# A convolution block with attention and an expert layer, one core: the first image begins beside a setup taken apart, score banks change places, and two small steps move to GpSimd

## The chip, the core and the metric

The kernel runs on one core of a Trainium2 chip. The metric is device time in microseconds of one execution. The core has TensorE (PE; its weight loads are shown as PEld), VectorE (DVE), ScalarE (ACT), GpSimd (POOL) and SyncE (SP), which here only starts DMAs. The engines run their own instruction streams in order and meet at semaphores. PSUM, which TensorE writes, is used as eight banks of 512 float32 columns.

## The reference

Input x is 8 images of 128 channels and 32 x 32 pixels. Cut to what matters (two layers, four heads of 16 channels, C = 64):

```
x = x + conv_block(layernorm_channels(x))
t = tokens(x);  t = t + experts(layernorm(t));  return image(t)

conv_block:  t = silu(bn(conv1x1(x)));  ys = [t[:, :64], t[:, 64:]]
  for i in range(2):
    z = silu(bn(conv3x3(ys[-1])));  q, k, v = conv1x1(z)
    a = softmax(q . (k + rw + rh) * 16 ** -0.5)        # 1024 x 1024, per head
    ys.append(ys[-1] + silu(bn(conv1x1(a . v))))
  return silu(bn(conv1x1(concat(ys))))

experts:  q = t @ W_q;  per head two similarity rows with 64 keys, the top 16 of each,
  16 x 16 sums, the top 16 of these, softmax of the scores;
  h = gelu(t . down[chosen]) * softmax;   result = h . up[chosen]
```

## The kernel before

**Setup.** SP issues every weight load of the list `LOADS` under one semaphore. VectorE waits for all of them, folds the batch norms into scales and biases (L811 to L824), scales the weights (L825 to L835), adds the position sums `pos` (L836, L837) and releases `nat_ready`. TensorE then transposes 45 weight blocks (L1092, list `TRANSPOSED`), VectorE copies each out of PSUM (L844), TensorE multiplies W_q with the keys (L1098, the fold) and VectorE copies that into `sim_w` (L847). Meanwhile GpSimd sets constants (L450 to L462). Only then does TensorE enter the loop over ticks. SP loads X of image 0 at its first tick, behind all of `LOADS`.

**Ticks.** Every engine runs the same loop over ticks `g`. Image `i` is at its tick `o = g - 64 i`, from -72 to 231, so several images are under way at once. Tables say which step stands at which tick: `OPEN` (mean, variance, normalisation, 1x1 convolution cv1), `CHAIN` (3x3 convolution, query and key, V), 32 ticks of scores for each of two layers (`START`), 32 of attention (`ATTEND`, 20 ticks later), `CLOSE`, and the expert part in eight tiles of eight ticks. In the steady stretch one layer of one image has a score step and one an attention step in each tick.

**Row maxima.** A softmax row has 1024 scores in two halves. For each head and group of 128 rows, TensorE computes the difference of the halves (L1139, bank `MX[1]`) from `Kd`, ScalarE takes its positive part into `above` (L680), TensorE computes the plain scores of the first half (L1143, bank `MX[0]`), and VectorE adds the two and reduces to the row maximum `mx` (L941). L1143 waits until the last maximum has been taken, since it has one bank:

```python
if pair >= 1:
    pe.wait_ge(mx_done, pair)
pe.matmul(PS[:, MX[0], :], Qs[l][0:SPLIT_ROWS, h, q0:q0 + 128], Ks[l][0:SPLIT_ROWS, h, 0:HALF], ...)
```

After 16 maxima VectorE negates them and splits them into two bfloat16 parts (`negated_parts`, L948, L953, L955, L957). One tick later TensorE turns the parts (L1151), ScalarE copies them, and SP writes them as two more rows of `Qs`. Attention then needs no subtraction: TensorE computes the shifted scores, two per tick, alternating between the banks `ST` (L1164), ScalarE takes the exp into `P` (L672), and every second tick TensorE weighs V with it (L1175).

**Parts.** After the query-key step (L1227, L992, result `F`), ScalarE and GpSimd split F into three bfloat16 parts (L701, L546, L705, L554), VectorE takes the difference of its halves (`difference`, L999, result `Fd`), which is split alike (L711, L559, L715, L566). SP writes the parts to memory and reads them back stacked into `Qs`, `Ks`, `Kd`.

Of the kernel before, what the change touches and what calls it, by code (L numbers as in the profile page):

```python
# [5 lines left out]
HC = 64  # L6
# [17 lines left out]
GEN, FFN, MX, ST, CH, PV = 0, 1, (2, 3), (4, 5), 6, 7  # L24
# [13 lines left out]
def build(nc, x, cv1_w, cv1_bn, cv2_w, cv2_bn, m_cv1_w, m_cv1_bn, m_qkv_w, m_rw, m_rh, m_cv2_w,  # L38
# [6 lines left out]
    with ctx:  # L45
# [18 lines left out]
        nat_cv1, nat_cv2 = F[:, 0:128], F[:, 128:384]  # L64
        nat_qk = F[:, 384:640].rearrange("p (l a c) -> p l a c", l=LAYERS, a=2)
        nat_v = F[0:HC, 640:896].rearrange("p (l a c) -> p l a c", l=LAYERS, a=2)
        raw_m2 = F[0:HC, 896:1024].rearrange("p (l c) -> p l c", l=LAYERS)
        R1 = sb("R1", [128, PX])
        nat_m2 = R1[0:HC, 0:256].rearrange("p (l h c) -> p l h c", l=LAYERS, h=HEADS)
        nat_down = R1[0:NC, 256:384]  # L70
        raw_rw = R1[:, 384:448].rearrange("p (l w) -> p l w", l=LAYERS)
        raw_rh = R1[:, 448:512].rearrange("p (l w) -> p l w", l=LAYERS)
        nat_cv2b = R1[:, 512:512 + HC + 1]
# [53 lines left out]
        nrest = sb("nrest", [128, 16])  # L127
# [8 lines left out]
        TC = [sb(f"TC{i}", [128, PX]) for i in range(2)]  # L136
        rstd2 = [sb(f"rstd2{i}", [128, TILES]) for i in range(2)]
# [26 lines left out]
        loaded = ctx.enter_context(nc.semaphore("loaded"))  # L164
# [11 lines left out]
        names = """x_in mean_ready xc_ready sq_ready var_ready veps_ready rstd_ready rbc_ready xn_ready cv1_ready  # L176
# [9 lines left out]
        (x_in, mean_ready, xc_ready, sq_ready, var_ready, veps_ready, rstd_ready, rbc_ready, xn_ready,  # L186
# [18 lines left out]
        def half_of(ap, half):  # L205
# [3 lines left out]
        TRANSPOSED = [(cv1_t[:, 0:64], nat_cv1[64:128, :], 128, 64), (cv1_t[:, 64:128], nat_cv1[0:64, :], 128, 64),  # L209
                      (cv2_a[0:64, :], nat_cv2[:, 64:128], 64, 128), (cv2_a[64:128, :], nat_cv2[:, 0:64], 64, 128),  # L210
                      (cv2_b[:, :], nat_cv2b[:, :], 65, 128), (cv2_c[:, :], nat_cv2[:, 192:256], 64, 128),
                      (cv1_bias[:, 0:64], bias_parts[64:128, 0, :], 3, 64),
                      (cv1_bias[:, 64:128], bias_parts[0:64, 0, :], 3, 64)]
        for l in range(LAYERS):
            TRANSPOSED += [(conv_pairs[:, l, dy, :], nat_conv[:, l, 3 * dy:3 * dy + 2, :].rearrange("p t n -> p (t n)"),
                            128, HC) for dy in range(3)]
            TRANSPOSED += [(conv_rest[:, l, dy, :], nat_conv[:, l, 3 * dy + 2, :], HC, HC) for dy in range(3)]
            TRANSPOSED.append((conv_bias[:, l, :], bias_parts[0:HC, 2 + l, :], 3, HC))
            TRANSPOSED += [(qk_t[:, l, :], nat_qk[:, l, :, :].rearrange("p a c -> p (a c)"), 128, 128),
                           (v_t[:, l, :], nat_v[:, l, :, :].rearrange("p a c -> p (a c)"), 128, HC),  # L220
                           (m2_t[:, l, :], nat_m2[:, l, :, :].rearrange("p h c -> p (h c)"), 128, HC)]
        for m in range(8):
            TRANSPOSED.append((wq_t[:, m, :], nat_wq[:, 128 * m:128 * m + 128], 128, 128))
            TRANSPOSED.append((keys_t[:, m, :], nat_keys[:, m // 4, 2 * (m % 4):2 * (m % 4) + 2, :]
                               .rearrange("p h c -> p (h c)"), 128, KEYS))
        TRANSPOSED.append((down_t[:, :], nat_down[:, :], 128, NC))
        NTR = len(TRANSPOSED)

        def tr_bank(n, rows, cols, at=0):
            return PS[at:at + rows, n % 8, 0:cols]  # L230

        LOADS = [(nat_cv1[:, :], cv1_w.rearrange("o i a b -> o (i a b)")),
                 (nat_cv2[:, :], cv2_w.rearrange("o i a b -> o (i a b)")),
                 (bn_cols[:, 0, :], cv1_bn.rearrange("s c -> c s")), (bn_cols[:, 1, :], cv2_bn.rearrange("s c -> c s")),
                 (nat_wq[:, :], W_q)]
        for l in range(LAYERS):
            LOADS += [(raw_conv[:, l, :], m_cv1_w[l].rearrange("o i a b -> o (i a b)")),
                      (bn_cols[0:64, 2 + l, :], m_cv1_bn[l].rearrange("s c -> c s")),
                      (bn_cols[0:64, 4 + l, :], m_cv2_bn[l].rearrange("s c -> c s")),
                      (raw_m2[:, l, :], m_cv2_w[l].rearrange("o i a b -> o (i a b)")),  # L240
                      (raw_rw[64:128, l, :], m_rw[l].rearrange("a h d b w -> (a h d b) w")),
                      (raw_rh[64:128, l, :], m_rh[l].rearrange("a h d w b -> (a h d b) w"))]
            for a in range(2):
                LOADS += [(nat_qk[:, l, a, :], m_qkv_w[l, 0:128].rearrange("o i a b -> o (i a b)")),
                          (nat_v[:, l, a, :], m_qkv_w[l, 128:192].rearrange("o i a b -> o (i a b)"))]
# [89 lines left out]
        def chain_before_t(i):  # L335

            return RANK[1, i - 2] if i > 1 else RANK[0, 0]
# [1006 lines left out]
```

## Time and profile before

| what | us |
|---|---|
| three runs | 1849.67, 1859.92, 1858.01 |
| median | 1858.01 |
| profiled execution, its own time | 1849.89 |
| its span, first to last instruction | 1848.1 |

The profile is of one execution. Its span is 1.8 us shorter than its time. In a row of the timeline stand the start in us, the duration, the engine, the line, the operation, what is written and read, and in brackets how long the engine was idle before and what ended that. Neighbours of one kind are merged and counted (x2).

### The profile page before, as it was taken

The page shows a single profiled execution, that of the slowest core. Times are in us where ns is not written, and L with a number is a line of the kernel's source. Part 1 is how long each engine was busy: PE and PEld are TensorE (multiplying, and loading weights), DVE is VectorE, ACT ScalarE, POOL GpSimd, SP SyncE. Part 2 cuts the span into 40 slices and gives each one's busy share as a digit, 9 for nine tenths or more (in the row PEclk, how much of TensorE's full clock was granted, in tenths as well). Part 3 has the DMA queues.
Part 4 walks back from the last instruction along what each step waited for, and adds up shares of the span by engine and source line. Part 5 has one row for each costly group of instructions (what it writes and reads, how often), then busy time and mean ns, then how long its engine had stood idle before and what let it go on. Part 6 is the DMA issues. An engine that isn't in the chain of part 4 may idle for free. (4 is left out here: it accounts for less than half of the span.)

```text
span 1848.1 us, 28841 instructions
## 1 busy us (share of the span) xinstructions
PE 1503.2 (81%) x6366; PEld 493.4 (27%) x6366; DVE 1338.5 (72%) x8828; ACT 1139.9 (62%) x2203; POOL 596.2 (32%) x1074
## 2 busy tenths in 40 slices
PE   1748889999989998999898999899988897678432
PEld 0312222223222323233223322332223222222110
DVE  3224143435898879888978888888888888888886
ACT  0026637876686768766867777777777865366221
POOL 3010120221244324433424343434333325323443
PEclk9957969999999999989999999999999999679655
DMA  1040223413041304130221204030403002100000
GB/s 46 18 75 18 49 56 61 79 48 47 16 79 54 44 25 80 51 47 25 53 54 44 46 32 81 29 61 27 74 28 44 10 27 56 21 24 7 6 1 12
DMA packets 49317, 76.34 MB, mean 41 GB/s; under 512 B 12436, under 2 KB 22264, under 8 KB 49144
## 3 DMA queue, kind: packets, MB, share of 16 engines
q1 hardware_dynamic: 49144, 74.51, 19.8%
q14 instruction: 122, 1.00, 0.2%
q8 instruction: 51, 0.84, 0.2%
HBM read 45.64 MB, written 24.12 MB: 38 GB/s over the span
## 5 line engine op out<-in xcount | busy, mean ns | idle before, releaser
L672 ACT ACTIVATE P<-PS 128x512 f32<-128x512 f32 x1024 | 557.2, 602 | 70.9 <-PE PS L1164 66.6
L941 DVE CUSTOM_DVE_ANT_0 above<-PS,above 128x512 f32<-128x512 f32 x512 | 350.5, 685 | 281.9 <-ACT above L680 265.2
L680 ACT ACTIVATE above<-PS 128x512 f32<-128x512 f32 x512 | 308.1, 602 | 307.6 <-PE PS L1139 305.4
L1164 PE MATMUL PS<-Qs,Ks 98*128 98x512 bf16 x1024 | 325.0, 396 | 15.8 <-ACT P L672 10.5
L1143 PE MATMUL PS<-Ks,Qs 96*128 96x512 bf16 x512 | 214.5, 419 | 111.2 <-DVE mx L941 110.0
L1175 PE MATMUL PS<-P,vt 128*32 128x512 f32 x2048 | 292.7, 646 | 2.9 <-ACT P L672 2.9
L1139 PE MATMUL PS<-Kd,Qs 96*128 96x512 bf16 x512 | 214.9, 420 | 31.1 <-ACT above L680 15.0
L1109 PE MATMUL PS<-sim_w,TC 128*128 128x512 f32 x256 | 159.9, 709 | 66.3 <-ACT sim L633 65.4
L868 DVE MATCH_REPLACE8 simr<-srt,sim 128x64 f32<-128x64 f32 x1024 | 200.4, 208 | 0.2 <-issue 0.2
L470 POOL TENSOR_TENSOR shf<-srt 128x256 f32<-128x256 f32 x64 | 39.2, 613 | 429.4 <-DVE srt L874 429.4
L1164 PEld LDWEIGHTS PS<-Qs,Ks 98*128 98x128 bf16 x1024 | 100.3, 101 | 156.8 <-ACT P L672 48.6
L874 DVE MAX8 srt<-simr 128x8 f32<-128x64 f32 x1024 | 135.8, 210 | 0.4
L859 DVE MAX8 srt<-sim 128x8 f32<-128x64 f32 x1024 | 135.7, 209 | 0.5 <-ACT sim L633 0.5
L1139 PEld LDWEIGHTS PS<-Kd,Qs 96*128 96x128 bf16 x512 | 51.7, 101 | 283.5 <-issue 171.6
L479 POOL TENSOR_TENSOR cand<-shf 128x64 f32<-128x64 f32 (+5 forms) x448 | 115.0, 294 | 5.0
L1143 PEld LDWEIGHTS PS<-Ks,Qs 96*128 96x128 bf16 x512 | 51.0, 100 | 240.2 <-DVE mx L941 214.9
L908 DVE MATCH_REPLACE8 candr<-top,candr 128x50 f32<-128x50 f32 x512 | 92.9, 195 | 0.0
L892 DVE MATCH_REPLACE8 candr<-top,cand 128x50 f32<-128x50 f32 x512 | 92.8, 194 | 0.0
L493 POOL TENSOR_TENSOR wts<-wts,rden 128x400 f32<-128x400 f32 x64 | 57.0, 890 | 99.5 <-DVE rden L918 98.6
L633 ACT ACTIVATE sim<-PS 128x512 f32<-128x512 f32 x128 | 76.7, 599 | 16.9 <-PE PS L1109 16.9
L487 POOL TENSOR_TENSOR wts<-e_all,e_rest 128x400 f32<-128x400 f32 x64 | 66.0, 1031 | 54.3 <-ACT e_rest L646 54.3
L868 DVE MATCH_VALUE_LOAD simr<-srt,sim 128x8 f32 x1024 | 81.8, 80 | 0.0
(173 smaller groups left out, 2039.2 us busy)
## 6 DMA issues: line engine op xcount, KB each, us to landing
part_scratch<-parts SPq DMA_DIRECT2D x48, 256.0 KB, 2.0
Qs<-part_scratch SPq DMA_DIRECT2D x96, 128.0 KB, 5.0
Ks<-part_scratch SPq DMA_DIRECT2D x96, 128.0 KB, 5.9
Kd<-difference_scratch SPq DMA_DIRECT2D x96, 64.0 KB, 7.7
Y<-Y SPq DMA_DIRECT2D x32, 136.0 KB, 2.3
X<-in_x SPq DMA_DIRECT2D x8, 512.0 KB, 7.6
t_scratch<-F SPq DMA_DIRECT2D x8, 512.0 KB, 3.2
T_res<-t_scratch SPq DMA_DIRECT2D x8, 512.0 KB, 3.7
```

What stands on the lines that cost most here:

```text
L479: last = pool.tensor_tensor(to, a, b2, ALU.add)
L672: act.activation(P[:, done % 2, h, :], PS[:, ST[n % 2], :], ACT.Exp, scale=float(HD) ** -0.5).then_inc(p_ready, 1)
L680: act.activation(above[pair % 2][:, :], PS[:, MX[1], :], ACT.Relu).then_inc(above_ready, 1)
L859: last = dve.max(srt[:, t % 2, r, 0:8], sim[:, t % 2, r, :])
L868: last = dve.match_replace(simr[:, r, :], srt[:, t % 2, r, 0:8], sim[:, t % 2, r, :], LOW)
L874: last = dve.max(srt[:, t % 2, r, 8:16], simr[:, r, :])
L941: dve.tensor_tensor_reduce(out=above[pair % 2][:, :], in0=PS[:, MX[0], :], in1=above[pair % 2][:, :], scale=1.0, scalar=LEAST, op0=ALU.add ...
L1109: pe.matmul(PS[:, FFN, :], TC[i % 2][:, 128 * t:128 * t + 128], sim_w[:, half * HALF:(half + 1) * HALF], start=True, stop=True).then_inc(s ...
L1139: pe.matmul(PS[:, MX[1], :], Qs[l][0:SPLIT_ROWS, h, q0:q0 + 128], Kd[l][:, h, :], start=True, stop=True).then_inc(md_ready, 1)
L1143: pe.matmul(PS[:, MX[0], :], Qs[l][0:SPLIT_ROWS, h, q0:q0 + 128], Ks[l][0:SPLIT_ROWS, h, 0:HALF], start=True, stop=True).then_inc(ma_ready, 1)
L1164: pe.matmul(PS[:, ST[n % 2], :], Ks[l][:, h, 128 * c:128 * c + 128], half_of(Qs[l][:, h, :], half), start=True, stop=True).then_inc(st_rea ...
L1175: last = pe.matmul(PS[32 * h:32 * h + 32, PV, :], vt[l][:, c, h, :], P[:, done % 2, h, :], start=(c == 0), stop=(c == TILES - 1))
```

## The change

Setup is taken apart. X of image 0 is loaded first, in halves with a semaphore each. The batch-norm loads go to ScalarE's queue; SP's list is split into loads that image 0 needs first and the rest. VectorE folds the batch norms as soon as their loads are in and enters the tick loop; the scaling of the first weights, the first 13 transposes, the scaling of the rest, the other 32 transposes and the fold are steps at ticks -50, -27, -16 and -15. The transposes use seven banks, without `CH`. GpSimd sets the constants that are needed first, then the rest at tick -50, and makes `pos`. The raw weights lie in `TC` instead of `F` and `R1`.

The banks of the scores change places. The difference score keeps bank 3 (`DIF`). The plain scores and the even shifted scores alternate between banks 2 and 4 (`TURN`), so that in each tick one has the one and the other the other. The odd shifted scores have bank 5 (`SECOND`).

`negated_parts`, in three instructions instead of four, and `difference` move from VectorE to GpSimd.

```diff
-GEN, FFN, MX, ST, CH, PV = 0, 1, (2, 3), (4, 5), 6, 7
+GEN, FFN, DIF, TURN, SECOND, CH, PV = 0, 1, 3, (2, 4), 5, 6, 7
...
+        TURN_FIRST, SET_CONSTANTS, SET_POS, PREPARE_REST, TURN_REST, FOLD = -50, -50, (-33, -32), -27, -16, -15
...
+        def pairs_before(g):
+
+            return sum(max(0, min(32, g - T_IMG * i - START[l])) for l, i in ATT)
+
+        def shifted_before(g):
+
+            return sum(max(0, min(32, g - T_IMG * i - START[l] - ATTEND)) for l, i in ATT)
...
         @block.sync
         def _(sp):
-            for to, of in LOADS:
-                sp.dma_start(to, of).then_inc(loaded, 16)
+            for half in range(2):
+                sp.dma_start(half_of(X, half), half_of(x[0], half)).then_inc((x0_in, x1_in)[half], 16)
+            for to, of in FIRST_LOADS:
+                sp.dma_start(to, of).then_inc(first_loaded, 16)
+            for to, of in REST_LOADS:
+                sp.dma_start(to, of).then_inc(rest_loaded, 16)
...
+            def set_constants():
+                for l in range(LAYERS):
+                    link(pool.memset(vt[l][:, :, :, :], 1.0))
+                    link(pool.memset(Ks[l][96:QK_ROWS, :, :], 1.0))
+                link(pool.memset(y_res[HC:HC + 1, :], 1.0))
+                for y in (Y0[1], Y1):
+                    link(pool.memset(y[:, :, :], 0.0))
+                pool.tensor_copy(identb[:, :], ident[:, :]).then_inc(const_ready, 1)
+                pool.wait_ge(const_ready, 3)
+
+            def set_pos(l):
+                pool.wait_ge(nat_ready, 1)
+                if l == 0:
+                    pool.wait_ge(first_loaded, 16 * len(FIRST_LOADS))
+                else:
+                    pool.wait_ge(rest_loaded, 16 * len(REST_LOADS))
+                pool.tensor_tensor(grid(pos[:, l, :]), raw_rw[:, l, :].unsqueeze(1).to_broadcast([128, IMG, IMG]),
+                                   raw_rh[:, l, :].unsqueeze(2).to_broadcast([128, IMG, IMG]), ALU.add).then_inc(pos_ready, 1)
...
+            def negated_parts(a, half):
+                q = 2 * a + half
+                pool.wait_ge(mx_done, 16 * q + 16)
+                if q > 1:
+                    pool.wait_ge(nt_ready, q - 1)
+                of = mx[:, half, :, :].rearrange("p i h -> p (i h)")
+                pool.tensor_tensor(nparts[:, half, :, 0], minus[:, :], of, ALU.mult).then_inc(nmax_ready, 1)
+                pool.tensor_tensor(nmax[:, :], minus[:, :], of, ALU.mult).then_inc(nmax_ready, 1)
+                pool.wait_ge(nmax_ready, 2 * q + 2)
+                pool.tensor_tensor(nparts[:, half, :, 1], nmax[:, :], nparts[:, half, :, 0],
+                                   ALU.subtract).then_inc(nb_ready, 1)
+
+            def difference(k):
+                pool.wait_ge(f_ready, 2 * k + 2)
+                if k > 0:
+                    pool.wait_ge(d3_ready, k)
+                pool.tensor_tensor(Fd[:, :], half_of(F, 1), half_of(F, 0), ALU.subtract).then_inc(fd_ready, 1)
...
         @block.scalar
         def _(act):
+            for to, of in BN_LOADS:
+                act.dma_start(to, of).then_inc(bn_loaded, 16)
...
-                    act.activation(P[:, done % 2, h, :], PS[:, ST[n % 2], :], ACT.Exp,
+                    act.activation(P[:, done % 2, h, :], PS[:, SECOND if h % 2 else TURN[1 - part], :], ACT.Exp,
...
-            dve.wait_ge(loaded, 16 * len(LOADS))
+            dve.wait_ge(bn_loaded, 16 * len(BN_LOADS))
...
+            def prepare_first():
+                dve.wait_ge(first_loaded, 16 * len(FIRST_LOADS))
+                link(dve.tensor_scalar(nat_cv1[:, :], nat_cv1[:, :], bn_half[:, 0:1], None, ALU.mult))
+                scale_conv(0)
+                dve.engine_nop().then_inc(nat_ready, 1)
...
-                dve.tensor_tensor_reduce(out=above[pair % 2][:, :], in0=PS[:, MX[0], :], in1=above[pair % 2][:, :],
+                if n % 16 == 0 and a > 0:
+                    dve.wait_ge(nb_ready, 2 * (a - 1) + half + 1)
+                dve.tensor_tensor_reduce(out=above[pair % 2][:, :], in0=PS[:, TURN[n % 2], :], in1=above[pair % 2][:, :],
...
-                pe.matmul(PS[:, MX[1], :], Qs[l][0:SPLIT_ROWS, h, q0:q0 + 128], Kd[l][:, h, :],
+                pe.matmul(PS[:, DIF, :], Qs[l][0:SPLIT_ROWS, h, q0:q0 + 128], Kd[l][:, h, :],
                           start=True, stop=True).then_inc(md_ready, 1)
-                if pair >= 1:
-                    pe.wait_ge(mx_done, pair)
-                pe.matmul(PS[:, MX[0], :], Qs[l][0:SPLIT_ROWS, h, q0:q0 + 128], Ks[l][0:SPLIT_ROWS, h, 0:HALF],
+                if pair >= 2:
+                    pe.wait_ge(mx_done, pair - 1)
+                if shifted_before(g):
+                    pe.wait_ge(p_ready, 2 * shifted_before(g) - 1)
+                pe.matmul(PS[:, TURN[n % 2], :], Qs[l][0:SPLIT_ROWS, h, q0:q0 + 128], Ks[l][0:SPLIT_ROWS, h, 0:HALF],
                           start=True, stop=True).then_inc(ma_ready, 1)
...
                 if n >= 2:
-                    pe.wait_ge(p_ready, n - 1)
-                pe.matmul(PS[:, ST[n % 2], :], Ks[l][:, h, 128 * c:128 * c + 128], half_of(Qs[l][:, h, :], half),
+                    pe.wait_ge(p_ready, n - 1 if n % 2 or n < 4 else n - 3)
+                if n % 2 == 0 and pairs_before(g):
+                    pe.wait_ge(mx_done, pairs_before(g))
+                pe.matmul(PS[:, SECOND if n % 2 else TURN[1 - n // 2 % 2], :], Ks[l][:, h, 128 * c:128 * c + 128], half_of(Qs[l][:, h, :], half),
...
             for g in range(FIRST_TICK, END_TICK):
+                if g == TURN_FIRST:
+                    turn(FIRST_TURNED, 0, 1)
+                if g == TURN_REST:
+                    turn(REST_TURNED, len(FIRST_TURNED), 2)
+                if g == FOLD:
+                    fold()
+                if g == 0:
+                    pe.wait_ge(sim_w_ready, 1)
+                    pe.wait_ge(const_ready, 3)
```

## Rows read from the trace of the kernel before

**Rows 1.** The page: span; DMA issues (count, size, us to landing).

```profile
span 1848.1 us, 28841 instructions
...
X<-in_x SPq DMA_DIRECT2D x8, 512.0 KB, 7.6
```

**Rows 2.** Timeline, setup, 0 to 59 us.

```profile
3.84 1.33 SPq L347 DMA_DIRECT2D bn_cols<-in_L_conv_m_cv_bn  x2
...
28.26 0.17 DVE L811 TENSOR_SCALAR bn_eps<-bn_cols 128x6 f32<-128x6 f32 x1 [27.00 <-DMA up_w<-in_L_ffn_up_embed]
...
31.19 0.29 DVE L825 TENSOR_SCALAR F<-F,bn_half 128x128 f32<-128x128 f32 x1
...
32.32 1.23 DVE L830 TENSOR_SCALAR late<-P,bn_half 64x576 f32<-64x576 f32 x1
...
40.72 1.34 PE L1092 MATMUL PS<-ident,F 64*128 64x64 f32 x5 [40.72 <-DVEq L840]
...
57.09 2.08 PE L1261 MATMUL PS<-X,mean_w 128*128 128x512 f32 x2 [1.39 <-DVE sim_w L847]
```

**Rows 3.** Timeline, image 0 up to its first scores.

```profile
67.45 1.66 POOL L571 TENSOR_TENSOR rstd<-veps,power 128x8 f32<-128x8 f32 x1 [51.10 <-DVE veps L1026]
...
81.83 0.60 PE L1217 MATMUL PS<-ones,conv_bias 3*64 3x512 bf16 x1 [2.17 <-POOL Y L576]
...
101.22 0.69 DVE L999 TENSOR_TENSOR Fd<-F 128x512 f32<-128x512 f32 x1
...
109.39 0.38 ACT L724 ACTIVATE vt<-PS 128x256 f32<-128x256 f32 x1 [2.05 <-PE PS L1231]
...
124.01 0.61 PE L1139 MATMUL PS<-Kd,Qs 96*128 96x512 bf16 x1 [14.65 <-DMA Kd<-difference_scratch]
```

**Rows 4.** Stretch 900 to 1100: length; busy us of PE, PEld, DVE, ACT, POOL; clock; DMA.

```profile
900.00:1100.00 200.00, 180.13 (x801) 58.30 (x801) 170.47 (x1136) 147.88 (x287) 77.04 (x138) 0.94 0.24 49
```

**Rows 5.** Waits, whole span: who waited for whom, us, times, longest.

```profile
DVE above L941 <- ACT above L680: 265.2, 211, 23.5
...
PE PS L1143 <- DVE mx L941: 110.0, 160, 2.1
...
PEld PS L1164 <- ACT P L672: 48.6, 78, 1.3
```

**Rows 6.** Timeline around 1006 us: row maximum, plain score, shifted score, two ticks on.

```profile
1005.39 0.68 DVE L941 CUSTOM_DVE_ANT_0 above<-PS,above 128x512 f32<-128x512 f32 x1
...
1006.14 0.39 PE L1143 MATMUL PS<-Ks,Qs 96*128 96x512 bf16 x1 [1.29 <-DVE mx L941]
1006.37 0.60 PE L1164 MATMUL PS<-Qs,Ks 98*128 98x512 bf16 x2
...
1010.90 0.69 DVE L941 CUSTOM_DVE_ANT_0 above<-PS,above 128x512 f32<-128x512 f32 x1 [0.67 <-ACT above L680]
```

**Rows 7.** Timeline, GpSimd's constants, the first after `power` and the last.

```profile
1.96 0.95 POOL L456 MEMSET vt<- 128x1024 f32 x1
...
16.06 0.29 POOL L462 CAST identb<-ident 128x128 bf16<-128x128 f32 x1
```

**Rows 8.** Groups by line: count | busy us, mean ns | idle before.

```profile
L546 POOL TENSOR_TENSOR R<-F,parts 128x512 f32<-128x512 f32 x32 | 37.0, 1156 | 100.5 <-ACT parts L701 100.5
...
L999 DVE TENSOR_TENSOR Fd<-F 128x512 f32<-128x512 f32 x16 | 21.1, 1320 | 0.1
...
L502 POOL TENSOR_TENSOR ws<-w 128x50 f32<-128x50 f32 x64 | 17.6, 274 | 5.0
...
L957 DVE CAST nparts<-nrest 128x16 bf16<-128x16 f32 x32 | 10.0, 312 | 1.1
...
L948 DVE TENSOR_SCALAR nmax<-mx 128x16 f32<-128x16 f32 x32 | 6.1, 190 | 0.2
```

**Rows 9.** Timeline at 898 to 901 us: a difference, and the plain score after it.

```profile
898.33 1.83 DVE L999 TENSOR_TENSOR Fd<-F 128x512 f32<-128x512 f32 x1
...
900.82 0.39 PE L1143 MATMUL PS<-Ks,Qs 96*128 96x512 bf16 x1 [1.27 <-DVE mx L941]
```

More of the change, by code:

```diff
@@ L126, in build @@
         nmax = sb("nmax", [128, 16])
[L127 removed]
+        minus = sb("minus", [128, 16])
         nparts = sb("nparts", [128, 2, 16, 2], bf16)
@@ L222, in build @@
[L222 to L235, printed above, removed]
@@ L387, in load_x @@
             def load_x(i):
-                if i > 0:
-                    sp.wait_ge(xc_ready, 2 * i)
-                sp.dma_start(X[:, :], x[i]).then_inc(x_in, 16)
+                sp.wait_ge(xc_ready, 2 * i)
+                for half in range(2):
+                    sp.dma_start(half_of(X, half), half_of(x[i], half)).then_inc((x0_in, x1_in)[half], 16)
             def move_t(i):
@@ L604, in _ @@
                             third_part(CHAIN[l][o - 2][1], k)
+                        if o == QK_END[l] + 2:
+                            difference(k)
                         if o == QK_END[l] + 3:
@@ new lines, in take_turned, with take_fold @@
+            def take_turned(turned, n0):
+                for n, (to, of, rows, cols, at0) in enumerate(turned, n0):
+                    dve.wait_ge(tr_ready, n + 1)
+                    dve.tensor_copy(to, turned_bank(n, rows, cols, at0)).then_inc(tr_copied, 1)
+            def take_fold():
+                dve.wait_ge(fold_ready, 1)
+                for r in range(2):
+                    last = dve.tensor_copy(sim_w[:, :].rearrange("p (a m r k) -> p r a m k", a=2, r=2, k=KEYS)[:, r],
+                                           PS[:, 2 * r:2 * r + 2, 0:256].rearrange("p a (m k) -> p a m k", k=KEYS))
+                last.then_inc(sim_w_ready, 1)
@@ L1154, in max_rows, with shifted @@
                 last.then_inc(nt_ready, 1)
-            def shifted(l, a, half, m):
+            def shifted(l, a, half, m, g):
                 c, h = m // HEADS, m % HEADS
@@ L1291, in _ @@
                             half, c, part = attend_at(rel)
-                            shifted(l, a, half, 4 * c + 2 * part)
-                            shifted(l, a, half, 4 * c + 2 * part + 1)
+                            shifted(l, a, half, 4 * c + 2 * part, g)
+                            shifted(l, a, half, 4 * c + 2 * part + 1, g)
                             if weigh_at(rel):
```

232 lines of the change are left out of this document (118 added, 114 removed).

## The prediction

> **What bounds the kernel now.** I read the page first for the span [rows 1]. The kernel has no single bound: a long opening before image 0 reaches its scores, a steady stretch, and a tail in which the last image's expert part runs alone. So I read each with its own view.
>
> The opening is read from the timeline of 0 to 125 us. VectorE waits until 28.26 us for the last of the setup loads, folds the batch norms, scales the weights, and TensorE starts its first transpose at 40.72 and its first matmul of image 0 at 57.09 [rows 2]. Nothing of an image runs before that, although its operand X needs no weight. From there image 0 goes through one serial chain until its first scores at 124.01 [rows 3]. During all of it the engines are mostly idle, so whatever is taken off this chain moves everything behind it.
>
> The steady stretch is read from the busy times of 900 to 1100 us: TensorE is at 180 of 200 us and VectorE at 170 of 200, at a granted clock of 0.94 [rows 4]. Both are nearly full, and the list of waits shows them stopping each other. TensorE stands at the plain-score matmul L1143 for `mx` 160 times, 110.0 us in all, and VectorE's row maximum L941 waits for ScalarE's positive part 211 times, 265.2 us [rows 5]. The timeline around 1006 us shows one such exchange: a row maximum that starts at 1005.39 holds L1143 until 1006.14 after 1.29 us of idle, the next shifted matmul goes at 1006.37, and the lateness comes back to VectorE as 0.67 us of idle at 1010.90 [rows 6]. So the time goes round a loop between VectorE and TensorE, and a microsecond taken from VectorE's late stretches, or from the way back, shortens the loop.
>
> **Part 1, the opening.** Image 0's X is now loaded first, in halves, and its mean no longer waits for a weight. What decides when it can go on is VectorE's queue: the batch-norm folding stands ahead of the first subtraction. The six small loads of it are now issued by ScalarE. Two such issues take 1.33 us [rows 2], so six take 4.0, from about 0.7 us on. A whole X load lands in 7.6 us [rows 1], which I take as the upper bound of the landing; the lower bound is nothing. So the folding starts between 4.7 and 12.3 us. It takes 31.19 - 28.26 = 2.9 us [rows 2], and ends between 7.6 and 15.2. The mean's matmul takes 2.08 us [rows 2] and needs half an X, 0.7 + 3.8 us, so it is done by then. I take 11 us for the subtraction, nearer the low end, since these loads are tiny. It was about 59.2 (57.09 + 2.08): minus 48.2 us, bounds 44 and 51.6.
>
> Two things come into that chain. The first 13 transposes of 45 now stand in TensorE's and VectorE's queues between the variance and the normalisation. VectorE scales cv1 and one conv weight, 0.29 + 1.23 us [rows 2]; the transposes by count are 13 of 77 matmuls in the 16.4 us from 40.72 to 57.09, about 2.8 us; together 4.5 with the gaps. The power on GpSimd, 1.66 us [rows 3], runs beside them, so 3 us show. Bounds: 0, and 4.6 with 13/45 of the 16.4 us. The second is `difference`, which moves into GpSimd's queue behind the two third parts: 1.16 us there [rows 8] instead of 0.69 beside them [rows 3], and ScalarE's first rounding now waits for it. I add 1.5, bounds 0.5 and 2.3.
>
> Costed at nothing, with cover: the remaining constants take GpSimd about 13 of the 14.4 us from 1.96 to 16.35 [rows 7], now after the power at some 20.8 us; they end near 34, and the copy of the first half into Y0, due at some 32, waits 2 us, but the convolution needs both halves and the second comes after 35 (81.83, the first convolution matmul [rows 3], less 45, is 36.8). Without that cover the 13 us would stand on the chain. The remaining weights are scaled under the convolution matmuls, which with the query-key step fill 19 us up to 101.22 [rows 3]. The other 32 transposes, the fold and the copy out of it, under 13 us, go after the query-key matmuls, while the parts travel through memory; V now comes after them, but before it ended at 109.39 + 0.38, 14 us ahead of the first score [rows 3]. The position sums, 2 x 1024 columns on GpSimd, or four times 1.16 = 4.6 us, fall in the convolution too. SP still issues every large load in one list; the last landed by 28.26 [rows 2] and is first wanted after 36.
>
> Sum of part 1: -48.2 + 3 + 1.5 = **-44 us**, bounds -37 and -51.
>
> **Part 2, the banks.** TensorE's plain score of a tick now writes the bank that the tick before did not use for it, so it waits for the maximum before last, and for the first exp of the last tick. The wait for the last maximum goes to the first shifted matmul, behind the plain score. It is not removed: it moves by one matmul. What a stop gains is one such matmul, 1006.37 - 1006.14 = 0.23 us [rows 6]. Over 160 stops [rows 5] that is 37 us, the upper bound; the lower is 0. What was queued behind L1143 (shifted matmuls, the weighing, the next difference score) moves up by that 0.23, and ScalarE's positive part and VectorE with it, but only where VectorE then has nothing else to do; where it is itself behind, the loop has no use for it. I take half: **-18 us**.
>
> **Part 3, VectorE's load.** The split of the maxima leaves VectorE: 32 times four instructions. The first costs 6.1 us in all, the last 10.0 [rows 8], the two between about the first's: 28 us. `difference` costs 21.1 us in 16 [rows 8]. Sum 49 us. Does all of it count? At 898.33 a difference takes 1.83 us and L1143 then waits 1.27 us [rows 9], so there it counts nearly whole; the splits stand in ticks in which VectorE also does long groups of the top-16 search. VectorE is not idle in 85% of the stretch [rows 4]; some of the gain will end in a new wait for ScalarE. I take three quarters, **-37 us**; bounds -10 and -49.
>
> [...] A difference takes 0.69 us at 101.22 and 1.83 at 898.33 with equal operands [rows 3, 9], and the mean is 1.32. [...] By VectorE's own 0.69 alone the 16 would be 11 us and not 21.1, and the sum 7 us less; I go by the measured total, because waiting holds VectorE's queue as much as work does.
>
> **Part 4, what GpSimd does to others.** It now makes three small instructions per split. The smallest two-input row is 0.274 us [rows 8], so 0.82 a split, 26 us over 32 if TensorE stood for each at L1151; it needs the parts one tick after the last maximum. GpSimd stands in order, and waits for `mx` with its candidates queued behind. Bounds 0 and 26; since two ticks lie between the row maxima of 1005.39 and 1010.90 [rows 6], a tick is some 2.8 us, which leaves 0.82 much room: I take **+3**.
>
> **Sum.** -44 - 18 - 37 + 3 = -96 us. The profiled execution took 1849.9 us with its span of 1848.1; that gives 1754. The median of the three runs, 1858.0, lies 8 us above the profiled time, and the lowest, 1849.7, at it; I add 6: **1760 us**.
>
> **The rivals.**
> Only the opening pays (0.15): the wait moves one matmul down, and what VectorE gives up turns into waiting for the positive part; for it speaks that VectorE already waits 265 us for ScalarE [rows 5]. Time 1849.9 - 44 + 6 = 1812.
> The opening pays half (0.12): a cover above fails, above all the 13 us of constants or the late V, and some 20 us come back: 1780.
> GpSimd holds what it took over (0.07): every split stops TensorE for 0.82 us and every difference shows with 1.16: 26 + 18 = 44 us given back, some 1801. Against it speaks the tick of 2.8 us. The Trainium skill, "GPSIMD Engine Reference", section "Engine selection", advises against two-input elementwise work on GpSimd as about twice slower than VectorE; by twice the first split instruction's 0.19, three would be 1.1 us and the splits 36 us. The row of 1.16 on GpSimd against a mean of 1.32 on VectorE [rows 8] does not show the factor here.
> Slower (0.04): the plain score now waits for an exp of the tick before. ScalarE does that exp after the positive part, and if it ends after TensorE comes to L1143, every tick pays. TensorE's weight loads wait for exps at L1164 78 times, 48.6 us [rows 5]. With 81 us from parts 1 and 3, it decides from 81 / 512 = 0.16 us a tick; at 0.3 us a tick the time would be 1849.9 - 81 + 154 + 6 = 1929.
> The forecast itself has 0.62.
>
> **Range and chances.** Of the values taken, the bounds lie 7, 19, 12 and 3 us below and 7, 18, 27 and 23 above; added as squares that is 24 and 40, so the forecast's own range is 1736 to 1800. To leave out no more than 2 in 10, I widen it to 1730 and 1808, which takes in the half opening and GpSimd's case. About 0.5% (9 us) is what a measurement of this kernel can tell from no change. Faster by more: all cases but the last, 0.94; within it 0.02; slower 0.04.
>
> **What would show it.** First mean matmul before 10 us, first scores at 78 to 86 instead of 124. L1143 hardly waiting for `mx`, and L1164 waiting for it instead, for some 60 us in all or less. Row maxima in the same order with VectorE's wait for the positive part shrunk a little, not grown by 49 us. L1151 waiting for GpSimd under 5 us in all. The steady image period, the distance of equal instructions, down by some 4%. If the first scores come after 95, part 1 is wrong; if the period is unchanged, parts 2 and 3 are.

## The result, and the profile after

| | us |
|---|---|
| changed kernel, median of 4 runs | 1805.86 (1794.17 to 1809.77) |
| kernel before, median of 4 runs on the same chip | 1853.84 (1843.62 to 1859.92) |
| ratio, with 95% interval | 0.9725 [0.9687, 0.9764] |
| profiled execution after, time and span | 1809.12 and 1807.3 |

Ratios here and below are of undisturbed runs alone: one run of e4, of 1815.3 us, stands in its median of 1810.0 us and not in its ratio.

Faster by 48 us where 98 was forecast (1760 against 1858). The time lies inside the range of 1730 to 1808, at its upper edge. So the direction held, and half of the size did not.

Which half? First the timeline of the changed kernel from 0 to 79 us, image 0 up to its first score; it answers to [rows 2, 3].

```profile
3.90 2.08 PE L1333 MATMUL PS<-X,mean_w 128*128 128x512 f32 x2 [3.90 <-DMA X<-in_x]
...
10.88 0.69 DVE L1086 TENSOR_TENSOR xc<-X,PS 128x512 f32<-128x512 f32 x1
...
33.15 0.29 POOL L493 CAST identb<-ident 128x128 bf16<-128x128 f32 x1
33.50 0.61 POOL L635 COPY Y<-F 64x512 f32<-64x512 f32 x1
...
34.34 0.67 POOL L635 COPY Y<-F 64x512 f32<-64x512 f32 x1 [0.23 <-DVE F L1101]
...
34.58 4.22 DVE L911 COPY TC<-TC 128x64 f32<-128x64 f32 x1
34.99 3.76 POOL L502 TENSOR_TENSOR pos<-TC 128x1024 f32<-128x1024 f32 x2
...
69.10 0.38 ACT L794 ACTIVATE vt<-PS 128x256 f32<-128x256 f32 x1 [2.06 <-PE PS L1302]
...
78.28 0.58 PE L1206 MATMUL PS<-Kd,Qs 96*128 96x512 bf16 x1 [9.22 <-DMA Kd<-difference_scratch]
```

VectorE's first subtraction starts at 10.88 (forecast: 11), the constants end at 33.44 (34), V is finished at 69.48 (69.10 + 0.38) and the first score waits for `Kd`, not for V, until 78.28. Before, it started at 124.01: 45.7 us earlier. Part 1 came as written.

The list of waits of the changed kernel over the whole span (who waited for whom: us, times, longest) answers to [rows 5].

```profile
DVE above L1023 <- ACT above L749: 290.7, 252, 13.4
...
PE PS L1235 <- DVE mx L1023: 36.4, 71, 2.0
...
ACT d_parts L780 <- POOL Fd L584: 27.2, 11, 4.0
PE PS L1263 <- POOL recs L591: 26.1, 17, 5.1
PE PS L1212 <- ACT P L741: 21.4, 70, 1.6
...
ACT d_parts L784 <- POOL Fd L618: 8.0, 9, 1.3
PEld PS L1220 <- POOL nparts L577: 3.5, 5, 0.8
PE PS L1212 <- DVE mx L1023: 3.1, 4, 1.2
```

The plain score (L1143, now L1212) waits for `mx` 3.1 us instead of 110.0, and the first shifted matmul (L1235) has 36.4 in its place: part 2 acts as described. The difference score (L1206), which keeps its one bank, waits for ScalarE 31.0 us instead of 15.0. But three lines were not foreseen. ScalarE waits 35.2 us (L780 and L784) for the difference on GpSimd, against 6.9 before. TensorE waits 26.1 us for `recs`, the spread of the softmax reciprocals, which GpSimd makes in the same queue, against 12.0 before. And VectorE's wait for ScalarE's positive part rose from 265.2 to 290.7 us, although VectorE has less to do; the forecast had it shrink a little.

The stretch from 900 to 1100 us of the changed kernel, columns as in [rows 4]:

```profile
900.00:1100.00 200.00, 182.68 (x822) 59.48 (x822) 165.34 (x1126) 146.41 (x288) 82.06 (x153) 0.97 0.25 53
```

VectorE has fallen from 170.5 to 165.3 us of 200, and 822 matmuls ran where 801 had, 2.6% more; the forecast wanted a period shorter by 4%. Longer stretches measure it better, cut where the first row maximum of a layer of an image starts: image 0 alone, the next stretch while the images join, and the seven layer steps after them. The kernel before, then the changed one:

```profile
125.40:241.60 116.20, 97.34 (x380) 28.19 (x382) 33.90 (x90) 61.79 (x115) 13.23 (x13) 0.82 0.19 40
241.60:472.00 230.40, 210.39 (x932) 65.83 (x928) 109.65 (x384) 157.61 (x305) 38.44 (x42) 0.92 0.28 54
472.00:1143.80 671.80, 613.12 (x2750) 201.40 (x2748) 570.87 (x3829) 493.31 (x961) 253.07 (x461) 0.95 0.24 49
```

```profile
79.60:207.30 127.70, 109.84 (x380) 30.54 (x382) 31.54 (x80) 61.97 (x115) 15.74 (x20) 0.71 0.19 36
207.30:444.70 237.40, 220.25 (x932) 68.76 (x928) 103.51 (x361) 157.91 (x305) 45.38 (x63) 0.89 0.28 53
444.70:1101.80 657.10, 601.87 (x2744) 198.15 (x2744) 548.42 (x3761) 490.05 (x960) 269.01 (x510) 0.97 0.25 50
```

The steady stretch is 14.7 us shorter (2.2%), while the two before it lost 18.5 us together, at granted clocks of 0.71 and 0.89 instead of 0.82 and 0.92. What is left to the end is about the same, 704.3 and 705.5 us.

### The profile page after: what moved, and what is told of

Its sections match the earlier page's. It is cut to its first block and busy times, and to the rows that moved or that the text cites. A ratio compares the mean times of both kernels' runs of the same rounds, so it can differ in the third digit from the quotient of the medians.

```text
span 1807.3 us, 29870 instructions
## 1 busy us (share of the span) xinstructions
PE 1519.1 (84%) x6366; PEld 496.1 (27%) x6366; DVE 1295.0 (72%) x8682; ACT 1136.3 (63%) x2203; POOL 636.7 (35%) x1189
## 5 line engine op out<-in xcount | busy, mean ns | idle before, releaser
L1023 DVE CUSTOM_DVE_ANT_0 above<-PS,above 128x512 f32<-128x512 f32 x512 | 355.0, 693 | 303.9 <-ACT above L749 290.7
L1235 PE MATMUL PS<-Qs,Ks 98*128 98x512 bf16 x1024 | 320.4, 393 | 54.5 <-DVE mx L1023 36.4
L1206 PE MATMUL PS<-Kd,Qs 96*128 96x512 bf16 x512 | 214.1, 418 | 42.2 <-ACT above L749 31.0
L1212 PE MATMUL PS<-Ks,Qs 96*128 96x512 bf16 x512 | 211.4, 413 | 25.5 <-ACT P L741 21.4
L1235 PEld LDWEIGHTS PS<-Qs,Ks 98*128 98x128 bf16 x1024 | 90.7, 99 | 228.7 <-issue 82.9
L1206 PEld LDWEIGHTS PS<-Kd,Qs 96*128 96x128 bf16 x512 | 51.8, 101 | 310.7 <-issue 177.8
L948 DVE MATCH_VALUE_LOAD simr<-srt,sim 128x8 f32 x1024 | 100.1, 98 | 0.0
L1176 PEld LDWEIGHTS PS<-sim_w,TC 128*128 128x128 f32 x256 | 43.4, 210 | 148.7 <-issue 148.3
```

The lines of the kernel that those rows point to most:

```text
L948: last = dve.match_replace(simr[:, r, :], srt[:, t % 2, r, 0:8], sim[:, t % 2, r, :], LOW)
L1023: dve.tensor_tensor_reduce(out=above[pair % 2][:, :], in0=PS[:, TURN[n % 2], :], in1=above[pair % 2][:, :], scale=1.0, scalar=LEAST, op0=A ...
L1176: pe.matmul(PS[:, FFN, :], TC[i % 2][:, 128 * t:128 * t + 128], sim_w[:, half * HALF:(half + 1) * HALF], start=True, stop=True).then_inc(s ...
L1206: pe.matmul(PS[:, DIF, :], Qs[l][0:SPLIT_ROWS, h, q0:q0 + 128], Kd[l][:, h, :], start=True, stop=True).then_inc(md_ready, 1)
L1212: pe.matmul(PS[:, TURN[n % 2], :], Qs[l][0:SPLIT_ROWS, h, q0:q0 + 128], Ks[l][0:SPLIT_ROWS, h, 0:HALF], start=True, stop=True).then_inc(ma ...
L1235: pe.matmul(PS[:, SECOND if n % 2 else TURN[1 - n // 2 % 2], :], Ks[l][:, h, 128 * c:128 * c + 128], half_of(Qs[l][:, h, :], half), start= ...
```

## Experiments

Differences below are differences of two ratios times 1850 us, so that each kernel is compared through its own runs of the kernel before. The four batches ran on four chips.

| kernel | difference on | split on | banks | median, us | ratio to before |
|---|---|---|---|---|---|
| e1_opening | VectorE | VectorE | old | 1807.7 | 0.9760 [0.971, 0.981] |
| e2_banks | VectorE | VectorE | new | 1786.6 | 0.9666 [0.9611, 0.9722] |
| e3_moves | GpSimd | GpSimd | old | 1823.9 | 0.9861 [0.9807, 0.9914] |
| e4_full (the changed kernel) | GpSimd | GpSimd | new | 1810.0 | 0.9756 [0.9686, 0.9825] |
| e5_split | VectorE | GpSimd | new | 1784.1 | 0.9646 [0.9603, 0.9689] |
| e6_diff | GpSimd | VectorE | new | 1820.9 | 0.9818 [0.9789, 0.9847] |
| e7_banks_again | VectorE | VectorE | new | 1794.2 | 0.9682 [0.9647, 0.9717] |
| e8_full_again | GpSimd | GpSimd | new | 1805.8 | 0.9742 [0.9697, 0.9788] |
| e9_early | GpSimd, 1 tick earlier | GpSimd | new | 1797.7 | 0.9689 [0.9656, 0.9721] |
| e10_ask_later | GpSimd, parts 1 tick later | GpSimd | new | 1788.3 | 0.9653 [0.9624, 0.9682] |
| e11_idle | VectorE, an idle copy of it on GpSimd | GpSimd | new | 1805.4 | 0.9723 [0.9691, 0.9754] |
| e12_slack | GpSimd, earlier, second part later | GpSimd | new | 1787.8 | 0.9635 [0.9598, 0.9672] |

### First batch: the parts of the change, one at a time

Theories of this batch: A, the opening is everything, the other parts cancel at about nothing; B, banks and moves gain what was predicted and the opening costs the next stretch some 20 us; C, one of banks and moves gains some 15 us and the other loses as much.

**e1_opening.** The opening alone; banks, split and difference as before.

```diff
-GEN, FFN, DIF, TURN, SECOND, CH, PV = 0, 1, 3, (2, 4), 5, 6, 7
+GEN, FFN, MX, ST, CH, PV = 0, 1, (2, 3), (4, 5), 6, 7
...
-                pool.tensor_tensor(Fd[:, :], half_of(F, 1), half_of(F, 0), ALU.subtract).then_inc(fd_ready, 1)
+                dve.tensor_tensor(Fd[:, :], half_of(F, 1), half_of(F, 0), ALU.subtract).then_inc(fd_ready, 1)
...
```

> The opening alone: banks, split and difference as before. Theory A (the opening is all of the gain; banks and moves are worth nothing in sum, and the 19 us lost between the first score of image 0 and chain 4 come from TensorE's clock, which may fall either way in any run): 40 to 48 us below the kernel before, ramp loss anywhere from 0 to 20 us. Rival B (banks and moves gain as predicted, and the opening itself costs the ramp some 20 us): 20 to 30 us below before. Rival C (one of banks and moves gains some 15 us and the other loses as much): as A here, told apart by the next two.

**e2_banks.** e1 with the new banks.

```diff
-GEN, FFN, MX, ST, CH, PV = 0, 1, (2, 3), (4, 5), 6, 7
+GEN, FFN, DIF, TURN, SECOND, CH, PV = 0, 1, 3, (2, 4), 5, 6, 7
...
```

> Opening and banks, with the split and the difference on VectorE. A: within 6 us of the opening alone; waits of L1143's kind for the maximum before last gone, replaced by waits for an exp and at the shifted matmul of about the same sum. B: 10 to 20 us below the opening alone. C: more than 8 us off the opening alone to one side.

**e3_moves.** e1 with split and difference on GpSimd, old banks.

```diff
-                dve.tensor_tensor(Fd[:, :], half_of(F, 1), half_of(F, 0), ALU.subtract).then_inc(fd_ready, 1)
+                pool.tensor_tensor(Fd[:, :], half_of(F, 1), half_of(F, 0), ALU.subtract).then_inc(fd_ready, 1)
...
```

> Opening and both moves to GpSimd, banks as before. A: within 6 us of the opening alone, VectorE's busy time 40 us less and its waiting for the positive part up by most of that. B: 25 to 40 us below the opening alone. C: more than 8 us off the opening alone, to the other side than the banks.

**e4_full.** The changed kernel again, no edit.

> The changed kernel once more, for a second trace on the same chip as the other three. A: the opening to the first score as in the first trace (78 to 80 us) and the tail equal; the time between first score and chain 4 differs by several us from the first trace, and by about half of the difference in time at half clock. If the ramp comes out as before (365 us, half clock as long as in the first trace within 5 us), the loss in the ramp belongs to the change and not to chance.

Measured: the opening is worth 44 us ((1 - 0.976) x 1850), the banks another 17, and the two moves to GpSimd cost 19 over the old banks (e3 against e1) and 17 over the new ones (e4 against e2). The runs of e1, e2 and e3 do not overlap (1802 to 1812, 1784 to 1800 and 1820 to 1833 us). Those of e4 spread from 1788 to 1815, so its own price is the least certain of these. That is theory C, with the moves as the losers.

e4 was also to say whether the changed kernel always loses 18.5 us in the two stretches behind its opening. It does not. Its profiled execution took 1788.0 us; these two stretches together, and then the steady one:

```profile
79.90:428.10 348.20, 314.11 (x1310) 96.59 (x1310) 135.04 (x441) 219.45 (x420) 61.09 (x83) 0.87 0.25 49
428.10:1085.20 657.10, 602.11 (x2744) 198.17 (x2744) 548.33 (x3761) 490.13 (x960) 269.04 (x510) 0.97 0.25 50
```

The two stretches take 348.2 us against 365.1 in the first trace and 346.6 before, and the steady stretch is as long as in the first trace.

### Second batch: which of the two moves

Theories: A, the difference costs, because ScalarE stands in order for it; B, the split costs, because GpSimd stands in order for the last row maximum; C, neither, only the clock of a run.

**e5_split.** The changed kernel with `difference` on VectorE.

```diff
-                pool.tensor_tensor(Fd[:, :], half_of(F, 1), half_of(F, 0), ALU.subtract).then_inc(fd_ready, 1)
+                dve.tensor_tensor(Fd[:, :], half_of(F, 1), half_of(F, 0), ALU.subtract).then_inc(fd_ready, 1)
...
```

> The changed kernel with `difference` back on VectorE: opening, banks and the split of the row maxima on GpSimd. Theory A (the difference on GpSimd costs, because ScalarE's first part of it stands in order in front of positive parts and exponentials, and waits longer for the 1262 ns subtraction than for VectorE's 898): the time comes near that of opening and banks alone, 1784 to 1792, and ScalarE's 27 us of waits for Fd go to under 10. Theory B (the split on GpSimd costs, because GpSimd waits in order for the last of sixteen row maxima, 112 us over the run, while the spread of the reciprocals and the ranking's work stand behind it): 1796 to 1812, with TensorE's wait for the spread still at 20 us or more. Theory C (with the new banks neither costs; only the clock of the run decides): 1785 to 1812, scattered as the changed kernel's own runs, and no order between the four kernels of this batch.

**e6_diff.** The changed kernel with the split on VectorE.

```diff
-                pool.tensor_tensor(nparts[:, half, :, 0], minus[:, :], of, ALU.mult).then_inc(nmax_ready, 1)
+                dve.tensor_scalar(nmax[:, :], mx[:, half, :, :].rearrange("p i h -> p (i h)"), -1.0, None,
+                                  ALU.mult).then_inc(nmax_ready, 1)
...
```

> The changed kernel with the split of the row maxima back on VectorE: opening, banks and `difference` on GpSimd. Theory A (the difference costs): 1796 to 1810, ScalarE's waits for Fd at about 27 us, TensorE's wait for the spread back near 12 us. Theory B (the split costs): 1784 to 1792, the same as opening and banks alone. Theory C (neither): scattered between 1785 and 1812 as the changed kernel's own runs.

**e7_banks_again** and **e8_full_again** are e2 and the changed kernel without an edit.

> Opening and banks alone a second time, beside the other three. Theories A and B: 1784 to 1795 again, at least 10 us under the changed kernel's median of the same chip. Theory C: within 8 us of the changed kernel's median.

> The changed kernel a third time, beside the other three. Theories A and B: a median of 1798 to 1812, above opening and banks alone by 10 us or more. Theory C: within 8 us of opening and banks alone; the run that ends early has the higher granted clock in either kernel.

Measured: the difference on GpSimd costs 25 us alone (e6 against e7) and 18 beside the split (e8 against e5), with intervals that do not touch. The split gains 7 alone (e5 against e7), where the intervals overlap, and 14 beside the difference (e8 against e6), where they just do not. Theory A, then, but e6 came 11 us above A's range, and the wait for the spread did not go back to 12 us (23.6). The waits of e7, e5 and e6 over the whole span:

```profile
DVE above L998 <- ACT above L726: 260.2, 233, 11.5
...
PE PS L1262 <- POOL recs L572: 13.5, 12, 4.2
...
ACT d_parts L761 <- POOL Fd L599: 7.8, 5, 3.5
```

```profile
DVE above L1015 <- ACT above L741: 269.9, 236, 11.9
...
ACT d_parts L776 <- POOL Fd L612: 7.3, 4, 3.5
```

```profile
DVE above L1006 <- ACT above L734: 298.8, 250, 14.2
...
ACT d_parts L765 <- POOL Fd L571: 27.3, 11, 4.1
PE PS L1262 <- POOL recs L578: 23.6, 17, 4.1
...
ACT d_parts L769 <- POOL Fd L605: 8.2, 9, 1.3
```

With the difference on GpSimd alone, ScalarE waits 35.5 us for `Fd` instead of 7.8, the wait for `recs` grows by 10, and VectorE's wait for the positive part by 39, more than the 19 us by which VectorE's busy time fell (1336.9 to 1318.2).

One such place in the timeline of the changed kernel (the profiled run of the result), at 935 to 940 us:

```profile
934.96 0.40 POOL L539 TENSOR_TENSOR w<-w 128x100 f32<-128x100 f32 x1
...
935.67 1.15 POOL L613 TENSOR_TENSOR parts<-R,parts 128x512 bf16<-128x512 f32 x1
...
936.78 1.26 POOL L584 TENSOR_TENSOR Fd<-F 128x512 f32<-128x512 f32 x1
937.98 0.61 POOL L591 COPY recs<-rec 128x512 f32<-128x512 f32 x1
938.08 0.63 ACT L780 ACTIVATE d_parts<-Fd 128x512 bf16<-128x512 f32 x1 [2.84 <-POOL Fd L584]
...
938.65 0.66 PE L1263 MATMUL PS<-ident,recs 128*128 128x128 f32 x4 [2.10 <-POOL recs L591]
...
939.33 0.69 DVE L1023 CUSTOM_DVE_ANT_0 above<-PS,above 128x512 f32<-128x512 f32 x1 [1.97 <-ACT above L749]
```

and the same place in e5, where VectorE makes `Fd`:

```profile
913.99 1.07 DVE L1060 TENSOR_TENSOR Fd<-F 128x512 f32<-128x512 f32 x1
...
917.24 1.16 POOL L607 TENSOR_TENSOR parts<-R,parts 128x512 bf16<-128x512 f32 x1
...
917.37 0.63 ACT L772 ACTIVATE d_parts<-Fd 128x512 bf16<-128x512 f32 x1
...
918.34 0.61 POOL L585 COPY recs<-rec 128x512 f32<-128x512 f32 x1
```

In e5 `Fd` is finished 2.3 us before ScalarE asks, since VectorE needs nothing but F for it. On GpSimd the subtraction stands behind the weights of the ranking (L539 is their end) and behind the third part L613, which needs ScalarE's second part. Measured from the start of that third part it starts 1.1 us behind, where VectorE started 3.3 us ahead. ScalarE stands idle for 2.84 us, then TensorE for 2.10 at the spread, and VectorE for 1.97 at the next row maximum. One late subtraction stops three engines. Its duration is not the matter: it takes 1.26 us on GpSimd, and on VectorE 1.27 on average in e5 (the expectation of e5 names 898 ns).

### Third batch: lateness, or GpSimd's busy time

Theories: A1, the cost is that `Fd` is late for ScalarE; A2, it is GpSimd's busy time, or its reading beside VectorE, wherever it stands.

**e9_early.** `difference` on GpSimd ahead of the third part of the second half.

```diff
-                        if o == QK_END[l] + 2:
+                        if o == QK_END[l] + 1:
                             difference(k)
```

> The changed kernel with `difference` still on GpSimd, but one tick earlier in its order, ahead of the third part of the second half, for which GpSimd waits for ScalarE. Theory A1 (the difference costs because it begins 6 to 8 us behind F's last half, where VectorE began 1 to 3 us behind it, and ScalarE stands in order for it): ScalarE's 27 us of waits for Fd fall under 10, TensorE's wait for the spread falls toward 13 us, and the time is 1778 to 1792, that of opening, banks and split (1784). Theory A2 (GpSimd's busy time or its reading beside VectorE is the cost, wherever it stands): 1798 to 1815, as the changed kernel.

**e10_ask_later.** ScalarE's parts of the difference, and GpSimd's steps between them, one tick later.

```diff
...
-                        if o == QK_END[l] + 3:
+                        if o == QK_END[l] + 4:
                             difference_first(k)
-                        if o == QK_END[l] + 4:
+                        if o == QK_END[l] + 5:
                             difference_second(k)
```

> The changed kernel with ScalarE's two difference parts and GpSimd's remainder and third part of the difference one tick later, `difference` itself where the change put it. Theory A1: ScalarE meets a finished Fd more often, its waits for it fall from 27 us to under 12, and the time is 1780 to 1798. Theory A2: 1798 to 1815. A third reading, that the parts of the difference are themselves due early (transposes or score weights wait for them): slower than the changed kernel, over 1812, with a new wait behind the parts.

**e11_idle.** e5 with a subtraction that nobody reads in the place of the change's.

```diff
+                pool.tensor_tensor(idle[:, :], half_of(pos[:, 0, :], 1), half_of(pos[:, 0, :], 0),
+                                   ALU.subtract).then_inc(idle_done, 1)
...
```

> Opening, banks and split, with `difference` on VectorE, and in GpSimd's order, where the change put it, a subtraction of the same size (128x512) into a buffer that nobody reads. Theory A1: nothing waits for it, so 1780 to 1796, near the 1784 of the same kernel without it. Theory A2: GpSimd's extra 16 x 1.26 us and its reading beside VectorE cost what they cost in the change: 1798 to 1815.

Measured: e10 came in A1's range (1788.3). e9 (1797.7) fell between the two, just below A2's. e11 (1805.4) fell where A2 put it and not where A1 did. The waits of ScalarE for the difference say why; e9, e10 and e11 in turn, over the whole span:

```profile
ACT d_parts L784 <- POOL Fd L618: 18.8, 10, 3.5
...
ACT d_parts L780 <- POOL Fd L584: 4.2, 4, 1.7
```

```profile
ACT d_parts L780 <- POOL Fd L584: 10.3, 9, 2.8
...
ACT d_parts L784 <- POOL Fd L618: 1.9, 3, 1.3
```

```profile
ACT d_parts L787 <- POOL Fd L621: 23.6, 16, 4.7
```

A1 was too narrow. In e9 the first link is no longer late, but now the second one is: the remainder L618 comes, in every second chain, behind the third part that `difference` now stands ahead of. In e11 nobody reads the idle subtraction, but it stands in order ahead of that remainder, and ScalarE waits 23.6 us for it instead of 7.3. So the wait moves along the chain of links between GpSimd and ScalarE. e11 costs 14 us against e5, and the intervals do not touch, but it alone cannot part the wait from the busy time.

### The last run: GpSimd keeps the work, ScalarE does not wait

**e12_slack.** `difference` one tick earlier as in e9, and only the second part of it later.

```diff
-                        if o == QK_END[l] + 2:
+                        if o == QK_END[l] + 1:
                             difference(k)
...
-                        if o == QK_END[l] + 4:
+                        if o == QK_END[l] + 5:
                             difference_second(k)
...
-                        if o == QK_END[l] + 4:
+                        if o == QK_END[l] + 5:
                             difference_third(k)
```

> The changed kernel with `difference` one tick earlier in GpSimd's order, and ScalarE's second difference part with GpSimd's third part of the difference one tick later. Theory A3 (what costs is ScalarE's wait, in order, for whichever link of the difference GpSimd has made late; over the kernels with the split so far 9, 12, 23, 24 and 35 us of such waits went with medians of 1784, 1788, 1798, 1805 and 1806): the waits fall to 10 us or less, and the time is 1776 to 1790. Theory B3 (GpSimd's longer busy time itself costs, and asking later only helped by chance): 1796 to 1810, with TensorE's wait for the spread of the reciprocals, 26 us where the difference is on GpSimd against 13 where it is not, as what remains.

Its waits:

```profile
DVE above L1023 <- ACT above L749: 280.9, 243, 13.9
...
PE PS L1263 <- POOL recs L591: 26.1, 17, 5.1
...
ACT d_parts L780 <- POOL Fd L584: 4.2, 4, 1.7
...
ACT d_parts L784 <- POOL Fd L618: 1.6, 1, 1.6
```

Measured: 1787.8 us, ratio 0.9635 [0.9598, 0.9672], 20 us under the changed kernel of e8 by the ratios, and faster than both kernels of this case. ScalarE's wait is 5.8 us, while GpSimd does all that it does in the change and the 26 us at `recs` are still there. That is what theory A3 says (ScalarE's wait, in order, for the late links is what the change paid), and not B3 (GpSimd's busy time; 1796 to 1810 us). e10, which only lets ScalarE ask a tick later, gains 16 against e8. What GpSimd's busy time and the wait at `recs` still cost is at most what VectorE's relief from the difference gives, since e12 stands level with e5; those two were not parted. Set against the ratios, the wait of the kernels with the new banks and the split goes with the time: 5.8 us (0.9635), 7.3 (0.9646), 12.2 (0.9653), 23.0 (0.9689), 23.6 (0.9723), 35.2 (0.9742). From e5 to e8 27.9 us of wait go with 18 us of time, about two thirds.

Two things limit this. The first is the place: the profiled executions do not show the price where the waits were read. In the steady stretch of the changed kernel ScalarE waits 12.8 us for the difference, and the stretch takes 657.1, 657.1 and 653.8 us (result, e4, e8). In e5 and e12 it waits nothing there, and the stretch takes no less; e5, then e12:

```profile
424.00:1081.00 657.00, 606.09 (x2744) 198.41 (x2744) 557.34 (x3768) 490.80 (x960) 261.64 (x503) 0.97 0.25 50
433.30:1094.00 660.70, 605.76 (x2740) 197.57 (x2736) 549.16 (x3762) 490.45 (x959) 269.28 (x510) 0.97 0.25 50
```

With the split on VectorE it does show, 672.1 us in e6 against 662.2 in e7. But the three traces of the changed kernel all have 35.2 us of this wait, though their executions took 1809.1, 1788.0 and 1797.1 us. The second is the granted clock of the runs, 0.881 to 0.897 in e8, 0.886 to 0.897 in e5 and 0.893 to 0.899 in e12. At 0.897 one run each took 1793.1 us in e8, 1784.4 in e12 and 1780.3 in e5. By these single runs the difference costs 13 us and the slack gives back 9. So the medians show that the late links cost time. In which stage, and how much of it comes with the clock, stays open; whether the waits lower the clock was not tested.

## Why the prediction was right in one half and wrong in the other

**Part 1, -44 us: right.** e1 measured 44. Its links came as worked out: the first subtraction at 10.88 us, the copy into Y0 of the first half held up by the constants until 33.50 but the second, at 34.34, on time, V hidden. The 13 us of constants and the late V, on which the rival "the opening pays half" hung, stayed under their covers. In the trace the first subtraction came 48.4 us earlier (59.27 before), and the chain behind it grew by 2.7 us where 4.5 had been added. That e1's gain is the forecast's to the microsecond is partly chance, since the interval is some 9 us to either side.

**Part 2, -18 us: right.** e2 against e1 gives 17, and e7 against e1 14, each with more than 10 us to either side. The stops at the plain score went from 110.0 us to 3.1, the new ones at the first shifted matmul come to 36.4 (with the banks alone, in e7, 2.6 and 52.9; under 60, as forecast). The halving was needed; that it is owed to the stops where VectorE is itself behind was not tested. The new wait of the plain score for an exp, on which the slower rival hung, is there 70 times, but at 0.31 us each (21.4 / 70), and not in all 512 ticks.

**Part 3, -37 us: wrong, the step that failed.** VectorE did get most of its 49 us off: it is busy 1295.0 us instead of 1338.5. By the experiments' profiles 24 us of that are the split (e5 against e7: 1312.5 and 1336.9) and 19 the difference, where 28 and 21 had been summed. The step "I take three quarters" failed. The split gained 7 us of the 24 that it took off where the difference stood on VectorE, and 14 where it stood on GpSimd; the difference gained nothing net even where its lateness is mended (e12 against e5: 2 us, within both intervals). Some 40 to 50% of what left VectorE came back as its wait for the positive part: 260.2 us with both on VectorE, 269.9 without the split, 280.9 without either in e12. The warning stood in [rows 5], 265 us of such waits, and the prediction priced it at a chance of 0.15. Where an engine already waits for a neighbour, here at 211 of 512 row maxima, its busy share of 85% does not say that its load is the limit.

**Part 4, +3 us: wrong in place and size.** The term was sized on the split and TensorE's wait for `nparts`, which is 3.5 us in all. The cost lay with `difference`, which had been charged nothing beyond image 0's opening: 18 to 25 us net by the medians, with ScalarE's waits for its links as the likeliest way. The prediction had named the wait ("ScalarE's first rounding now waits for it") but only for image 0, with 1.5 us. It did not ask what stands ahead of the instruction in GpSimd's order in the other fifteen chains. Beside it, the Trainium skill, "GPSIMD Engine Reference", section "Engine selection", which calls two-input work on GpSimd about twice slower, had been set against VectorE's mean of 1.32 us [rows 8], a mean that mixes 0.69 us with 1.83, as at 898.33 [rows 9]. By the 0.69 of 101.22 [rows 3], where GpSimd stood idle, the trace agrees with the page: 1.26 us on GpSimd is 1.8 times as long.

**The sum.** By the runs: -44 (opening), -14 to -17 (banks), and then either -7 (split) and +18 (difference), or +25 (difference) and -14 (split): -47 to -50 both ways. The -48 of e8 is met by construction; the first result has -51 (2.75% of 1850) and e4 -45. The rival that came nearest in number, "GpSimd holds what it took over" (1801), was right that the difference shows and wrong that the split stops TensorE. "Only the opening pays" (1812) was near because the banks' gain and the difference's loss about cancel. Of its mechanism the half on VectorE's load held in good part, the half on the banks did not.

## What to carry to other kernels

A step that moves to another engine is priced by its place in that engine's order: what stands ahead of it, what that waits for, and who waits, in order, at the far end. Its duration is the smaller part. And load taken off an engine counts only where that engine arrives last; if it already waits often for a neighbour, part of the gain becomes waiting. If such a move must be made, give the consumer a tick of slack: here that alone recovered 16 us by the medians (e10), and 20 with the step itself a tick earlier (e12).

## What the hardware showed unexpectedly

A copy of 64 columns beside GpSimd took twenty times as long. In the kernel before, the timeline has this copy at 31.90 us, on VectorE:

```profile
31.90 0.20 DVE L827 COPY R<-F 128x64 f32<-128x64 f32 x1
```

After, it is L911 in the first listing: 4.22 us, from 34.58, ending as the two position sums on GpSimd (34.99 to 38.75) end. The Trainium skill, "SBUF — State Buffer", section "Who interferes with whom", names copies among the VectorE instructions that can run in a mode which takes the port pair shared with GpSimd, and says that whichever engine comes first then has it for a whole instruction while the other stands still. The trace agrees: GpSimd was at work when the copy came (the copy into Y0 at 34.34), and the copy ended only with GpSimd's work. It stood over the end of that copy and both sums, more than one instruction, and in the traces of all the experiments it takes 4.22 or 4.23 us. Here the convolution hid it.

TensorE's clock was at its lower level for some 40 us around image 0's first scores in both kernels, and moved with them. The stretches of 64 to 106 us after, and of 109 to 154 us before:

```profile
64.00:106.00 42.00, 28.41 (x88) 10.73 (x86) 15.37 (x41) 12.95 (x23) 2.28 (x4) 0.54 0.38 59
```

```profile
109.00:154.00 45.00, 24.33 (x62) 7.58 (x61) 14.44 (x42) 12.13 (x21) 1.64 (x1) 0.54 0.35 57
```

A granted clock of 0.54 is nearly all at 1.2 GHz instead of 2.4. TensorE was busy 28.4 of the 42 us after and 24.3 of the 45 before; ahead of that it had been busy 43.3 of 64 us at 0.92, and 49.7 of 109 us at 0.95. In the stretches behind it the same kernel does not repeat itself: in e2 and e7, which are equal, image 0 alone takes 124.0 and 115.6 us, at 0.73 and 0.80. The 18.5 us that the changed kernel's profiled run lost there is mostly of that kind, since e4 lost 1.6 and e8 7.4 in the same two stretches; how much belongs to the later `Fd`, which delays image 0's second layer too, was not separated.
